# A hybrid attention and mixture kernel: the first mixture's outputs gathered inside the linear attention, and identity matmuls added on TensorE

**Trace summary.** One profiled execution on the slowest core, in us unless ns is written; L12 is line 12 of the kernel. 1 busy time (PEld: TensorE's weight loads), 2 busy tenths in 40 slices (PEclk: granted clock), 3 DMA queues, 4 the chain that ended last, 5 costly groups with the idle time before them and its releaser, 6 DMA issues.

```text
span 1102.4 us, 20911 instructions
## 1 busy us (share of the span) xinstructions
PE 794.8 (72%) x6476; PEld 497.7 (45%) x6476; DVE 641.2 (58%) x2142; ACT 444.6 (40%) x762; POOL 482.4 (44%) x598
## 2 busy tenths in 40 slices
PE   2678788888888888876379920488988868189910
PEld 0233333333333333226269920267777757179910
DVE  3577777767777676645634424257876754634412
ACT  0265655655555565551034410244444421034400
POOL 5044444343535353243065246445455533165255
PEclk9997978687878687785579965799999985589955
DMA  9100000000000000003022411000000002022323
GB/s 283 56 2 1 0 0 0 0 0 0 0 0 0 0 0 0 1 1 113 11 60 76 64 55 45 0 1 1 1 0 1 1 1 77 8 69 73 60 82 86
DMA packets 41432, 33.89 MB, mean 31 GB/s; under 512 B 5056, under 2 KB 36176, under 8 KB 41376
## 3 DMA queue, kind: packets, MB, share of 16 engines
q1 hardware_dynamic: 36384, 22.90, 7.1%
q0 software_dynamic: 4992, 10.23, 4.4%
HBM read 20.80 MB, written 12.32 MB: 30 GB/s over the span
## 4 chain that ended last, share of the span: by engine, by line
PE 61%; DVE 16%; issue 9%; POOL 7%; ACT 4%; DMA 2%; DVEq 1%; SPq 1%; POOLq 0%; ACTq 0%
PE PS L1360 9%; PE PS L1345 5%; POOL XH L747 5%; DVE masked L1624 4%; PE PS L1353 3%; PE PS L826 3%; PE PS L860 3%; PE PS L448 2%; PE PS L1369 2%; PE PS L1325 2%; PE PS L499 2%; PE PS L500 2%; PE PS L502 2%; PE PS L501 2%; PE PS L520 2%
## 5 line engine op out<-in xcount | busy, mean ns | idle before, releaser
L1624 DVE CUSTOM_DVE_ANT_0 masked<-PS,later 128x384 f32<-128x384 f32 (+3 forms) x512 | 237.3, 488 | 104.2 <-PE PS L1345 100.8
L1521 ACT ACTIVATE PR<-PS 128x1024 f32<-128x1024 f32 (+3 forms) x256 | 177.4, 707 | 148.9 <-PE PS L1353 148.3
L1762 POOL TENSOR_SCALAR_AFFINE_SELECT PR<-PR 128x512 f32<-128x512 f32 x128 | 81.6, 637 | 227.2 <-ACT PR L1521 227.2
L1345 PE MATMUL PS<-KQ 24*128 24x384 f16 (+3 forms) x512 | 142.6, 351 | 52.3 <-DVE QA L1624 44.9
L742 POOL DMA_INDIRECT work<-rows_x,source_i x92 | 87.2, 948 | 121.1 <-DVE source_i L701 65.6
L1360 PE MATMUL PS<-PR,VP 128*32 128x512 f32 (+3 forms) x1024 | 126.7, 575 | 1.8 <-POOL PR L1762 1.8
L711 DVE SCALAR_TENSOR_TENSOR HL<-PS,HH 128x512 f16<-128x512 f32 x92 | 63.6, 691 | 83.8 <-ACT HH L557 83.8
L1345 PEld LDWEIGHTS PS<-KQ 24*128 24x128 f16 x512 | 40.0, 93 | 121.4 <-DVE QA L1624 116.7
L747 POOL DMA_INDIRECT XH<-sorted_y,place_i x64 | 60.4, 944 | 66.6 <-DMA sorted_y<-work 47.7
L557 ACT ACTIVATE HH<-PS 128x512 f16<-128x512 f32 x92 | 54.9, 597 | 85.0 <-PE PS L502 85.0
L1353 PE MATMUL PS<-KQ 32*128 32x256 f16 (+3 forms) x512 | 87.4, 342 | 1.9 <-ACT PR L1521 1.9
(11 more groups left out here) (224 smaller groups left out, 1786.3 us busy)
## 6 DMA issues: line engine op xcount, KB each, us to landing
sorted_y<-work SPq DMA_DIRECT2D x22, 256.0 KB, 2.4
rows_x<-XH SPq DMA_DIRECT2D x16, 256.0 KB, 2.3
X<-in_x SPq DMA_DIRECT2D x8, 256.0 KB, 5.2
XH<-in_w SPq DMA_DIRECT2D x1, 2048.0 KB
out<-X SPq DMA_DIRECT2D x8, 256.0 KB, 2.4
work<-rows_x,source_i POOLq DMA_INDIRECT x92, 2.8
XH<-sorted_y,place_i POOLq DMA_INDIRECT x64, 2.5
ropecc<-in_rope_cos SPq DMA_DIRECT2D x1, 512.0 KB, 4.3
```

The lines of the kernel that those rows point to most:

```text
L1345: pe.matmul(PS[:, MX0 + m % 2, 0:n], KQ[r, g, 1, k * P:(k + 1) * P], KQ[r, g, 0, 0:n], start=True, stop=True).then_inc(mx_ready, 1)
L1521: nc.scalar.activation(PR[:, k % 2, 2 * p:2 * p + 2, 0:n], PS[:, SC0 + 2 * p:SC0 + 2 * p + 2, 0:n], ACT.Exp, scale=SCALE).then_inc(exp_don ...
L1624: nc.vector.tensor_tensor_reduce(out=masked[:, m % 2, 0:n], in0=PS[:, MX0 + m % 2, 0:n], in1=later[:, T - n:T], scale=-1.0, scalar=BIG, op ...
L1762: nc.gpsimd.affine_select(out=pr, in_=pr, compare_op=ALU.is_ge, fill=0.0, base=0, pattern=[[0, HG], [1, P]], channel_multiplier=-1).then_i ...
```

**Old kernel.**

| what | us |
|---|---|
| median of 3 runs | 1104.94 (1103.48 to 1115.23) |
| the profiled execution's own time | 1104.15 |
| span of the profile | 1102.4 |

**Task.**

```python
x = x + softmax_attention(layernorm(x))     # 16 heads of 8 channels, rotary, causal
x = x + mixture(layernorm(x))               # 8 experts, the best one for each token
x = x + gated_linear_attention(layernorm(x))# 4 heads, chunks, decay
x = x + mixture(layernorm(x))               # same weights as the first mixture
...
# mixture
gate_probs = jax.nn.softmax(x @ gate_w.T, axis=-1)
expert_idx = jnp.argmax(gate_probs, axis=-1)
expert_w = jnp.take_along_axis(gate_probs, expert_idx[:, None], axis=1)[:, 0]
for e in range(n_experts):
    ye = jax.nn.relu(x @ w1[e] + b1[e]) @ w2[e] + b2[e]
    sel = (expert_idx == e)[:, None]
    out = out + jnp.where(sel, ye * expert_w[:, None], 0.0)
```

**Patch.** The identity matmuls (keep_clock) write a PSUM bank that nothing reads at that time. Each streams 512 float16 columns through a 128x128 identity. In the attention they stand at fixed places of the steps (g, k), 19 in each batch but the last, which has 17; in each mixture there are 83, most of them between the waits of the routing chain and ahead of the experts. The first mixture's gathers back are issued by GpSimd inside the linear attention: those of batches 0 and 1 ahead of it, those of batch 2 ahead of its body, and those of batch b + 3 in the body of b, one behind each causal mask. They go to a buffer of their own (EXPERT_OUT) and no longer to XH. VectorE adds them and makes the statistics of batch b + 2 in the body of b, and GpSimd makes that batch's reciprocal deviations there. The loops over the linear attention's batches are written out on VectorE and GpSimd. The second mixture's gathers stay behind its last store.

```diff
+        EXPERT_OUT = work[:].rearrange("p a n -> p (a n)").rearrange("p (t c) -> p t c", c=C)
...
         def moe_pe(pe, f):
+            def keep_clock(count):
+
+                for _ in range(count):
+                    pe.matmul(PS[:, Y_BANK + 1, :].rearrange("p (a n) -> p a n", a=TB), ident16[:], ident16[:].unsqueeze(1).broadcast_to([P, TB, P]), start=True, stop=True)
+
+            def keep_clock_from(step, count):
+
+                pe.wait_ge(route_step, R * f + step)
+                keep_clock(count)
+
             def turn_rows(b, par):
...
+            keep_clock(12)
             turn_rows(0, 0)
             for b in range(B - 2):
                 turn_rows(b + 1, (b + 1) % 2)
                 gate_logits(b, b % 2)
+                keep_clock(1)
             turn_rows(B - 1, 1)
             gate_logits(B - 2, 0)
             gate_logits(B - 1, 1)
+            keep_clock(4)
+            for step in (2, 4, 5):
+                keep_clock_from(step, 3)
...
+            for step in (10, 13, 15, 18):
+                keep_clock_from(step, 4)
+            for step in (21, 23):
+                keep_clock_from(step, 6)
+
             pe.wait_ge(tiles_marked, f + 1)
             for n in range(NT):
                 if n % (NT // 4) == 0:
+                    if n > 0:
+                        keep_clock(2)
...
                 if n == 0:
+                    pe.wait_ge(sources, f + 1)
+                    keep_clock(18)
                     turn(0, 0)
...
+        def batch_rstd(pool, run, b):
...
-                dve.wait_ge(gathered[b], 16 * TB * (f + 1))
-                for t in range(TB):
-                    n = b * TB + t
-                    ins = nc.vector.scalar_tensor_tensor(out=X[:, b + 1, t, :], in0=XH[:, n, :], scalar=weight[:, n:n + 1], in1=X[:, b + 1, t, :], op0=ALU.mult, op1=ALU.add)
-                ins.then_inc(moe_done, 1)
-                if f == 0:
-                    dve.wait_ge(moe_done, b + 1)
-                    token_moments(b + 1)
+        def experts_added(dve, f, b, tiles_of=range(TB)):
+
+            dve.wait_ge(gathered[b], 16 * TB * (f + 1))
+            for t in tiles_of:
+                n = b * TB + t
+                ins = nc.vector.scalar_tensor_tensor(out=X[:, b + 1, t, :], in0=EXPERT_OUT[:, n, :], scalar=weight[:, n:n + 1], in1=X[:, b + 1, t, :], op0=ALU.mult, op1=ALU.add)
+            return ins
+
+        def mixed_moments(dve, b):
+
+            dve.wait_ge(mix_added, 2 * b + 2)
+            for n in range(b * TB, (b + 1) * TB):
+                ins = nc.vector.bn_stats(mstats[:, TB + n, :], X[:, b + 1, n % TB, :])
+            ins.then_inc(mix_moments, 1)
+            dve.wait_ge(mix_moments, b + 1)
+            for n in range(b * TB, (b + 1) * TB):
+                ins = nc.vector.bn_aggr(mmeanvar[:, n, :], mstats[:, TB + n, :])
+            ins.then_inc(moe_aggregated, 1)
...
-            for n in range(NT):
-                pool.indirect_dma_start(out=XH[:, n, :], out_offset=None, in_=sorted_y, in_offset=bass.IndirectOffsetOnAxis(place_i[:, n:n + 1], 0)).then_inc(gathered[n // TB], 16)
+
+        def gather_out(pool, n):
+
+            pool.indirect_dma_start(out=EXPERT_OUT[:, n, :], out_offset=None, in_=sorted_y, in_offset=bass.IndirectOffsetOnAxis(place_i[:, n:n + 1], 0)).then_inc(gathered[n // TB], 16)
...
                 decayed(b, 0)
+                if rows:
+                    experts_added(dve, 0, b + 2, (0, 1)).then_inc(mix_added, 1)
                 diff(b, 2)
+                if rows:
+                    experts_added(dve, 0, b + 2, (2, 3)).then_inc(mix_added, 1)
                 if after:
                     if mid:
 
                         dve.wait_ge(g_gated, b)
                     gates_out(b + 1, 1 - q, 0)
                 decayed(b, 1)
+                if rows:
+                    mixed_moments(dve, b + 2)
                 diff(b, 3)
+                decayed(b, 2)
+                decayed(b, 3)
                 if rows:
                     normal_rows(b + 2)
-                decayed(b, 2)
-                decayed(b, 3)
                 states(b)
...
-            normal_rows(0, True)
-            keys(0, 0)
-            normal_rows(1)
+            for a in range(2):
+                experts_added(dve, 0, a, (0, 1)).then_inc(mix_added, 1)
+                experts_added(dve, 0, a, (2, 3)).then_inc(mix_added, 1)
+                mixed_moments(dve, a)
+                normal_rows(a, a == 0)
+                if a == 0:
+                    keys(0, 0)
             gates_out(0, 0, 0)
             gates_out(0, 0, 1)
             decay_start(0, 0)
             decay_end(0, 0)
-            body(0, 0, mid=False, late=False)
-            body(1, 1, late=False)
-            with dve.Fori(0, B // 2 - 2) as i:
-                for q in range(2):
-                    body(2 * i + 2 + q, q)
-            body(B - 2, 0, rows=False)
-            body(B - 1, 1, after=False, rows=False)
+            for b in range(B):
+                body(b, b % 2, mid=b > 0, late=b > 1, after=b < B - 1, rows=b < B - 2)
...
         def gla_pool(pool):
-            token_rstd(pool, 1)
-            pool.wait_ge(attn_done, 1)
+            for n in range(2 * TB):
+                gather_out(pool, n)
             nc.gpsimd.memset(gones, 1.0).then_inc(gla_ones, 1)
...
                     causal(b, c)
+                    if b + 3 < B:
+                        gather_out(pool, (b + 3) * TB + c)
+                    if c == 2 and b + 2 < B:
+                        batch_rstd(pool, 1, b + 2)
                 if mid:
                     norm(b - 1)
                 if after:
                     gate(b + 1, 1 - q)
 
+            for a in range(2):
+                batch_rstd(pool, 1, a)
+            for n in range(2 * TB, 3 * TB):
+                gather_out(pool, n)
             gate(0, 0)
-            body(0, 0, mid=False)
-            body(1, 1)
-            with pool.Fori(0, B // 2 - 2) as i:
-                for q in range(2):
-                    body(2 * i + 2 + q, q)
-            body(B - 2, 0)
-            body(B - 1, 1, after=False)
+            for b in range(B):
+                body(b, b % 2, mid=b > 0, after=b < B - 1)
...
+            def keep_clock(count, misc):
+
+                pe.wait_ge(misc_freed, misc.base + misc.n)
+                for _ in range(count):
+                    pe.matmul(misc32.rearrange("p (a n) -> p a n", a=TB), ident16[:], ident16[:].unsqueeze(1).broadcast_to([P, TB, P]), start=True, stop=True)
...
+                        if (k == 3 and g > 0) or (k == 0 and g != 1):
+                            keep_clock(2 if k == 3 else 1, misc)
                         if k == 1 and (not last or g + 2 < NG):
+                            keep_clock(1, misc)
                             to_rows(u + 2, (g + 2) % NG, misc)
                             turned = misc.base + misc.n
...
+                        if k == 3 and g > 0:
+                            keep_clock(2, misc)
                         if k == 0:
                             yu_back(u, misc)
...
             moe_dve(dve, 1)
+            for b in range(B):
+                experts_added(dve, 1, b).then_inc(moe_done, 1)
...
             moe_pool(pool, 1)
+            for n in range(NT):
+                gather_out(pool, n)
```

More of the change, by code:

```diff
@@ L363, in block_program @@
         moe_done = sem("moe_done")
+        mix_added = sem("mix_added")
+        mix_moments = sem("mix_moments")
         waited = sem("waited")
@@ L584, in token_moments, with token_stats @@
             ins.then_inc(moe_moments, 1)
-        def token_stats(dve, run):
-            dve.wait_ge(moe_moments, B * (run + 1) + 1)
+        def token_stats(dve, f):
+            dve.wait_ge(moe_moments, B * (f + 1) + 1)
             for b in range(B):
@@ L593, in token_stats @@
                 ins.then_inc(moe_aggregated, 1)
+        def batch_rstd(pool, run, b):
+            n = slice(b * TB, (b + 1) * TB)
+            pool.wait_ge(moe_aggregated, B * run + b + 1)
+            nc.gpsimd.tensor_scalar(mvareps[:, n], mmeanvar[:, n, 1], EPS, None, ALU.add).then_inc(moe_vareps, 1)
+            pool.wait_ge(moe_vareps, B * run + b + 1)
+            nc.gpsimd.tensor_tensor(mrstd[:, n], mvareps[:, n], neghalf[:, n], ALU.pow).then_inc(moe_rstd, 1)
         def token_rstd(pool, run):
             for b in range(B):
[L598 to L602, removed]
+                batch_rstd(pool, run, b)
         def moe_dve(dve, f):
-            token_stats(dve, 2 * f)
+            token_stats(dve, f)
             def logits_out(b):
@@ L719, in moe_dve @@
                     low(q + 1, (q + 1) % 2)
-            for b in range(B):
-                dve.wait_ge(gathered[b], 16 * TB * (f + 1))
-                for t in range(TB):
-                    n = b * TB + t
-                    ins = nc.vector.scalar_tensor_tensor(out=X[:, b + 1, t, :], in0=XH[:, n, :], scalar=weight[:, n:n + 1], in1=X[:, b + 1, t, :], op0=ALU.mult, op1=ALU.add)
-                ins.then_inc(moe_done, 1)
```

(8 more changed lines are left out.)

**Predicted.** Bounds: GpSimd's gathers ahead of the linear attention, TensorE at half clock in the attention, TensorE turning rows in the mixtures. Sum: 1105 - 33 (gathers) - 24 (attention) - 8 (mixtures) = 1040 us, range 995 to 1078 us.

**Outcome.** New time over old: 0.9432, so faster.

The kernel after the change took 1045.05 us (median of 4 runs, 1040.37 to 1047.24) against 1105.26 us: a ratio of 0.9432, 95% interval 0.9367 to 0.9497. The profiled execution took 1045.82 us, its span is 1043.0 us, and its mean granted clock rose from 0.80 to 0.90.

The account below looks back on a forecast made before the run.

Parts of the forecast that it names:

- the gathers (33 us): Between first mixture and linear attention: 24 of 32 gathers move inside, start 41 us earlier, 8 us given back, 33 us saved.
- the attention (24 us): Attention batches: if the clock holds for about half of the lost stretches, each gains 3 us, 24 in all.
- the mixtures (8 us): Both mixtures: experts that start at full clock gain 3 us; 4 us taken for each mixture, 8 in the sum.
- The linear attention starts 41 us earlier: Ahead of the linear attention: TensorE waits for 8 gathers (10 us) and some 4 us more, starting near 659.
- 8 us are given back inside it: Linear attention: moved gathers (30 us) and VectorE work (3 us per batch) cost 1.3 us in each of 6 bodies.
- Full clock was to give 12 us a batch: Attention: some 24 us of each 54 us batch at half clock; full clock takes 12 us less, VectorE passes two thirds.
- 2 us on the path for the identities: Attention: 19 identity matmuls at an estimated 0.22 us each cost 4 us a batch, half of it in idle time.
- The guess that half of the slow stretches would go: Attention: the clock was assumed to hold for about half of the stretches lost to half clock, giving 3 us a batch.
- The prediction had doubted that single identities would raise the clock: Mixtures: turning rows keeps TensorE full at half clock for 16 us, and single identities may not raise it.
- The strongest case for slower: Attention's identities do not hold the clock, gathers stall the masks by 20 us: about 1125 us; slower by over 1% 0.05.
- its 66 us: Slower case, attention: 150 identities running at half speed, 0.44 us each, put 66 us on the bound.

**Why the prediction was right in its sum, and where its terms were off.**

1040 us was forecast and 1045.05 us measured. The main cause of the gain is the move of the gathers, which gives about half of it: with it alone, and no identity anywhere, the kernel took 1074.85 us against 1103.43 us of the kernel before on the same chip. The identities give the other half. Leaving out the attention's identities from the full change gave 1062.61 us, leaving out those of the mixtures 1058.2 us, so they are worth some 17 and 13 us; with the 29 us of the gathers that is 59 of the 60 us measured. Each of the three is uncertain by 8 us or more, from the intervals of the ratios. That the forecast came within 5 us is in part luck: the gathers (33 us) and the attention (24 us) were put 4 and 7 us too high, the mixtures (8 us) 5 us too low and in the wrong step.

- **The linear attention starts 41 us earlier.** Right, and as reasoned: it waited for one engine alone, GpSimd, with 32 gathers 1.25 us apart and eight sets of deviations. With 8 gathers ahead of it the stretch fell from 55.4 to 13.1 us, 42.3 us less, and it was 13.1 us in every variant.
- **8 us are given back inside it, 1.3 us in each of 6 bodies.** The size of one body was about right, the place incomplete and the cause left open. A batch at full clock grew from 22.88 to 24.20 us (one other took 23.4 us). GpSimd's gathers have no part in it (24.13 us with them left out), VectorE's additions have 0.6 to 0.7 us; the rest is open. The forecast left out the opening: from the first matmul to the first combined output it grew from 32.4 to 39.1 us. For 3.9 of these 6.7 us the trace shows the reason: VectorE adds, measures and normalises batch 1 before it copies the first gates. That copy (L1096) came 11.0 us after the start, where it had come 7.2 us after it, and TensorE waited for it. The rest of the opening was not separated: VectorE also adds and measures batch 2 there, and the mean clock was 0.85 where it had been 0.93. The other 5.2 of the 11.9 us lie behind the first combined output. Instead of 8 us, 11.9 us were given back in the profiled execution and 14.5 to 18.6 us in the four variants whose linear attention is identical; their mean clocks there were 0.91 and 0.87 to 0.89.

The rows of the timeline around this wait, after (start, length, engine, line, what, and the idle time ahead of it); the linear attention starts at 636.40:

```profile
646.39 1.20 DVE L1087 TENSOR_SCALAR XN<-X,mmeanvar,mrstd 128x128 f32<-128x128 f32 x4 [1.55 <-POOL mrstd L628]
647.42 0.68 DVE L1096 COPY PR<-PS 128x512 f32<-128x512 f32 x1
...
648.16 2.03 PE L850 MATMUL PS<-ropecc,XT 128*128 128x256 f32 x4 [2.36 <-DVE PR L1096]
```

The same copy before, where the start was at 699.82:

```profile
706.97 0.69 DVE L1055 COPY PR<-PS 128x512 f32<-128x512 f32 x1 [0.20 <-PE PS L808]
```

- **The identities in the attention bring 24 us, 3 us a batch.** Right in direction, too large: 14.2 us in the traces, 17.6 us by medians, some 2 us a batch. The 3 us do not follow from the terms given for them. Full clock was to give 12 us a batch, of which two thirds are let through; half of these 8 us, less 2 us on the path for the identities, is 2 us a batch and 16 us in all. A batch was also taken as 54 us with 24 us at half clock, where the settled ones take 58.1 us with 27.4. The guess that half of the slow stretches would go was near: over seven batches the time at half clock, worked out from each batch's mean clock (length x (1 - clock) / 0.5), fell from 174 to 75 us. Two sizes were off and partly cancel. The identities cost more than thought, an estimated 3.0 us a batch on the path, seen by comparing batches at the same clock of 0.83 (55.76 us without, 58.8 us with), where 2 us was forecast. And a microsecond at half clock is worth less than half a microsecond: without identities a batch gained 2.3 us (58.09 to 55.76) for 8.6 us less at half clock, 0.27 us each; with them 4.7 us (58.8 to 54.1) for 13.7 us less, 0.34 us each. By 0.34 us the 99 us are 34 us, and less 3.0 us in each of seven batches that leaves 13 us; the seven batches were 13.4 us shorter. The Trainium skill's page "TensorE: Matmul & The Clock Gate", section "Terms", gives the penalty as about half of the time at half clock. For these 99 us that rule would give an estimate of 50 us, and the trace does not agree. That TensorE is not the only bound of the loop, with VectorE busy for 41.7 us of each batch, is the likely reason; no run here separates it.
- **The mixtures gain 4 us each, 3 of it by experts that start at full clock.** Wrong in the step and too small in the sum: 13 us by medians, 14.8 us in the traces, none of it in the first mixture's experts (96.4 us before, 96.7 us after). It is the turning of rows with its logits that gained, 20.6 to 12.7 us; the routing chain behind it took 18.9 us, with VectorE busy for 17.0 of them, and takes 19.5 us. The prediction had doubted that single identities would raise the clock while float32 rows are turned; they did, from 0.50 to 1.00, with 12 ahead and one behind each of six batches. With the mixtures' identities alone left out the turning was back at 0.50 and the stretch to the list of sources at 39.5 us. The Trainium skill's page "TensorE: Matmul & The Clock Gate", section "Part 4: PE-mode transpose", says that full clock does not engage for transpose-mode. The trace before agrees, with TensorE busy for 16.00 of 16.00 us at 0.50 while it turned rows and made logits; after, the same work with identities among it ran at 1.00. And the 18 identities ahead of the experts ended 4.3 us before the rows arrived, and the clock fell again 0.4 us after the experts began: they ran at 0.50 for 6.8 us, where before it had been their first 7.9 us.

The strongest case for slower, identities that do not hold the clock and gathers that stall the masks by 20 us, did not come about: the clock was 0.94 or 0.97 in four of seven batches, and the gathers cost nothing. Its 1125 us also needs half of its 66 us to fall into idle time, which it does not say; with all of them on the bound its terms give 1158 us. The first half of the case was not idle, though. With 128 columns in each identity the clock was not held, one batch took 60.42 us, and the first row was turned at 513.7 us, 5 us later than in the kernel before.

**What to carry to other kernels.**

When a stage starts only after every piece of the one before has been fetched by one engine, fetch as much as its first two steps need and issue the rest from gaps of that engine inside the stage: of 42 us saved 24 to 30 stayed, and gathers in GpSimd's gaps were free. What the opening then has to do before its first result cost more here than in the middle (6.7 us against 1.3 us a batch), so later pieces may do better behind the first step's own copies; that was not tried. Matmuls added to hold TensorE's clock paid where TensorE was busy all the time at half clock (8 us in 21 us of turning rows), little in a loop that another engine shares (2 us in 58), and nothing where VectorE's chain sets the pace or where they ended before the work arrived. Compare steps at the same granted clock to see what they cost.

**What the runs showed of the hardware that was not expected.**

- TensorE was busy for all of a stretch and stayed at half clock: turning rows and making logits in float32, it was busy for 16.00 of 16.00 us at 0.50. With identities of 512 float16 columns ahead and between, the same work ran at 1.00.
- The same code ran at other clocks from batch to batch and kernel to kernel. The linear attention, identical in four variants and the kernel after, took 230.1 to 236.8 us, and the same batch of it 24.5 us at 1.00 in one of them and 25.3 us at 0.93 in another. With VectorE's additions left out, so with less work, one batch took 27.30 us at 0.81.
- The profile gives one identity matmul in the attention a mean of 402 ns, while 18 in a row ahead of the experts took 4.04 us, 0.22 us each, with their starts 215 or 216 ns apart. The Trainium skill's page "TensorE: Matmul & The Clock Gate", section "Part 1: The HAM clock gate", gives 215.7 ns from start to start for 512 columns at full clock, and the trace agrees.
